# Register fills, the first gated product and the idle matmuls of a sorted mixture-of-experts block with an FP4 feed-forward

### What is the reference?

```python
x = x + xattn(_layernorm(x), token_ids, ctx, ctx, ctx)   # Wg = Wu = Wd = ctx, 4 experts of 256x256
x = x + ffn(_layernorm(x), gate, up, down)               # FP4 weights, 2048x256 each

# xattn, for each expert e:
g = silu(einsum('bsd,fd->bsf', h, Wg[e])); u = einsum('bsd,fd->bsf', h, Wu[e])
y = einsum('bsf,df->bsd', g * u, Wd[e])
out = where(expert_ids == e, y, out)

# ffn:
gate = xt @ dequant(gate_w).T;  up = xt @ dequant(up_w).T
out = (gelu_tanh(gate) * up) @ dequant(down_w).T
# dequant: two 4-bit codes per int, a table of 16 values, one scale for 32 values
```

### Which lines change?

VectorE's and ScalarE's tile numbers are worked out in smaller portions at other places. gated(0) stands ahead of ln_stats(2). gather(4) stands ahead of inv_std(1). The loads of the second part of the FP4 codes wait for the gathers of tiles 0 to 5 instead of tile 3. On GpSimd the second part of the scales and dequant_gu(1) come ahead of dequant_d(0), and inv_std(5) behind it. The three keep_warm calls with 9, 3 and 4 matmuls are gone. copy_item_a(3) comes ahead of copy_item_h(4), and decode_d(1) moves from before the low parts of h into the first pair of the feed-forward.

```diff
@@ -240,9 +240,10 @@
 
             load_codes(0, 0, EARLY)
             load_scales(0, 0, EARLY)
-            sp.wait_ge(s_x[3], 16)
+            for j in range(6):
+                sp.wait_ge(s_x[j], 16)
             load_codes(1, EARLY, NPAIR // 2)
-            for j in range(CT, TT):
+            for j in range(6, TT):
                 sp.wait_ge(s_x[j], 16)
             sp.dma_start(d_sc[:, :, :], down_s.rearrange("(h p) b -> p h b", p=P)).then_inc(s_dsc, 16)
             sp.wait_ge(src_ps, 1)
@@ -303,11 +304,13 @@
                 nc.gpsimd.indirect_dma_start(out, bass.IndirectOffsetOnAxis(ap=src[:, j:j + 1], axis=0),
                                              x_sb[:, j * D:(j + 1) * D], None).then_inc(s_out[j], 16)
 
-            def dequant_gu(g):
+            def dequant_gu(g, reused=False):
 
 
                 pool.wait_ge(gu_codes, g + 1)
                 for m in range(2):
+                    if reused:
+                        pool.wait_ge(w_ps, m + 1)
                     nc.gpsimd.tensor_tensor(
                         gu_nat[:, m, :, :].rearrange("p i (b c) -> p (i b) c", c=BLOCK),
                         gu_code[:, 256 * m:256 * (m + 1)].bitcast(fp8).rearrange("p (b c) -> p b c", c=BLOCK),
@@ -342,15 +345,15 @@
                 pool.wait_ge(s_gusc[part], 32)
                 for m in range(2):
                     shift_scales(gu_sc[:, m, first:end, :].rearrange("p g b -> p (g b)"))
-                pool.wait_ge(scales_ok, 5 if part else 2)
+                pool.wait_ge(scales_ok, 4 if part else 2)
 
             gather(0)
             gather(1)
             gather(2)
             inv_std(0)
             gather(3)
+            gather(4)
             inv_std(1)
-            gather(4)
             gather(5)
             gather(6)
             inv_std(2)
@@ -359,14 +362,14 @@
             dequant_gu(0)
             inv_std(3)
             inv_std(4)
-            inv_std(5)
+            shift_gu_scales(1, EARLY, NPAIR)
+            dequant_gu(1, True)
             pool.wait_ge(s_dsc, 16)
             shift_scales(d_sc[:, :, :].rearrange("p h b -> p (h b)"))
-            pool.wait_ge(scales_ok, 3)
+            pool.wait_ge(scales_ok, 5)
             dequant_d(0)
+            inv_std(5)
             inv_std(6)
-            shift_gu_scales(1, EARLY, NPAIR)
-            dequant_gu(1)
             for t in range(NPAIR):
                 if 0 < t < LATE:
                     dequant_gu(t + EARLY)
@@ -568,12 +571,9 @@
             pe.wait_ge(code_ok, 1)
             code = pe.value_load(item_code[0:1, 0:1], min_val=0, max_val=E ** ITEMS - 1)
             expert = [first_column(nc.tensor, code, i) for i in range(ITEMS)]
-            keep_warm(9)
             transpose_item_h(0)
-            keep_warm(3)
             pe.wait_ge(cT_ok, 4)
             item_in(0)
-            keep_warm(4)
             transpose_item_h(1)
             transpose_a(0)
             item_in(1)
@@ -712,14 +712,15 @@
 
             act.wait_ge(code_ok, 1)
             code = act.value_load(item_code[0:1, 0:1], min_val=0, max_val=E ** ITEMS - 1)
-            copy_c(0, 0)
-            copy_c(0, 1)
-            tile = [tile_number(nc.scalar, code, i) for i in range(CT)]
-            copy_c(1, 0)
-            copy_c(1, 1)
+            tile = [0]
+            for half in range(2):
+                for kt in range(KT):
+                    copy_c(half, kt)
+                    n = len(tile)
+                    tile += [tile_number(nc.scalar, code, i) for i in (n, n + 1)]
             normalise_item(0)
+            tile += [tile_number(nc.scalar, code, i) for i in range(len(tile), ITEMS)]
             copy_item_h(0)
-            tile += [tile_number(nc.scalar, code, i) for i in range(CT, ITEMS)]
             normalise_item(1)
             normalise_item(2)
             silu(0)
@@ -740,8 +741,8 @@
             normalise_item(7)
             normalise_item(8)
             silu(3)
+            copy_item_a(3)
             copy_item_h(4)
-            copy_item_a(3)
             normalise_item(9)
             normalise_item(10)
             normalise(0, 0)
@@ -941,16 +942,17 @@
             dve.wait_ge(s_gupk[0], 32)
             decode_gu(0)
             ln_stats(0)
-            tile = [tile_number(nc.vector, code, i) for i in range(CT)]
+            tile = [tile_number(nc.vector, code, i) for i in range(3)]
             ln_shift(0)
             ln_stats(1)
             plan_masks()
             ln_shift(1)
+            tile += [tile_number(nc.vector, code, i) for i in range(3, 5)]
+            gated(0)
             ln_stats(2)
-            tile += [tile_number(nc.vector, code, i) for i in range(CT, ITEMS)]
-            gated(0)
             ln_shift(2)
             ln_stats(3)
+            tile += [tile_number(nc.vector, code, i) for i in range(5, ITEMS)]
             gated(1)
             residual1(0)
             ln_stats(4)
@@ -975,8 +977,6 @@
             ln_stats(6)
             gated(4)
             ln_shift(6)
-            dve.wait_ge(d_nat_ok, 1)
-            decode_d(1)
             for kt, psum in enumerate((ps_h, ps_w)):
                 lo_h(0, kt, psum)
             gated(5)
@@ -1002,7 +1002,7 @@
                 if last:
                     for kt, psum in enumerate((ps_h, ps_w)):
                         lo_h(1, kt, psum)
-                elif not first:
+                else:
                     decode_d(t + 1)
                 multiply(2 * t + 1, 1)
                 if early:
```

### What does the profiler show before the change?

The page is one execution under the profiler, slowest core; times in us unless marked ns, Lnnn a source line. Parts: engine busy times, 40 slices in busy tenths (PEclk is TensorE's granted clock), DMA queues, the critical chain, the costliest instruction groups (busy, mean ns, idle before and its releaser), DMA issues.

```text
span 207.4 us, 3153 instructions
## 1 busy us (share of the span) xinstructions
PE 186.3 (90%) x1059; PEld 158.7 (77%) x1059; DVE 107.3 (52%) x241; ACT 78.1 (38%) x138; POOL 92.6 (45%) x116
## 2 busy tenths in 40 slices
PE   4783399798999999999999999999999999999950
PEld 1641388686888888888888888888888888888840
DVE  3752348769568789888898834231121112111150
ACT  2333256558343646343434344323223232323210
POOL 6665810053065756646464732265523422243233
PEclk9999589999999999999999999999999999999995
DMA  5336195000000000000000000000000000000002
GB/s 171 111 77 227 30 260 179 0 2 0 5 0 0 3 0 0 0 3 0 0 0 3 0 2 0 3 25 25 25 28 0 0 0 0 3 0 0 0 25 76
DMA packets 6781, 6.67 MB, mean 32 GB/s; under 512 B 2928, under 2 KB 6000, under 8 KB 6768
## 3 DMA queue, kind: packets, MB, share of 16 engines
q1 hardware_dynamic: 6000, 4.40, 7.1%
q0 software_dynamic: 768, 2.10, 3.4%
HBM read 5.44 MB, written 1.05 MB: 31 GB/s over the span
## 4 chain that ended last, share of the span: by engine, by line
PE 83%; DVE 5%; DMA 4%; POOL 3%; issue 2%; DVEq 1%; POOLq 1%; ACT 1%; ACTq 0%
PE bank L395 44%; PE bank L522 22%; PE bank L442 4%; PE bank L466 4%; DMA x_sb<-in_x,src 4%; PE bank L488 3%; PE bank L499 2%; POOL out_x L303 1%; POOL x_sb L297 1%; PE bank L454 1%; PE bank L404 1%; PE bank L431 1%; DVEq L190 1%; DVE d_pk L833 1%; POOLq L38 1%
## 5 line engine op out<-in xcount | busy, mean ns | idle before, releaser
L329 POOL TENSOR_TENSOR prod_lo<-prod,prod_hi 128x512 fp32r<-128x512 f32 x31 | 40.4, 1303 | 61.5 <-ACT prod_hi L630 61.5
L395 PE MATMUL bank<-hT_hi,wgu_hi 128*128 128x512 f32 x128 | 51.4, 401 | 0.4 <-DVE hT_lo L801 0.4
L991 DVE TENSOR_TENSOR prod<-act_sb,bank 128x512 f32<-128x512 f32 x31 | 21.3, 686 | 57.3 <-PE bank L395 57.2
L395 PE MATMUL bank<-hT_hi,wgu_lo 128*128 128x512 f32 x128 | 50.6, 396 | 0.0
L395 PE MATMUL bank<-hT_lo,wgu_hi 128*128 128x512 f32 x128 | 50.5, 395 | 0.0
L691 ACT ACTIVATE act_sb<-bank 128x512 f32<-128x512 f32 x32 | 19.2, 599 | 41.9 <-PE bank L395 41.9
L522 PE MATMUL bank<-wd_hi,prod_hi 128*128 128x256 f32 x128 | 33.0, 291 | 0.0
L522 PE MATMUL bank<-wd_lo,prod_hi 128*128 128x256 f32 x128 | 31.9, 281 | 0.0
L630 ACT ACTIVATE prod_hi<-prod 128x512 fp32r<-128x512 f32 (+1 forms) x33 | 20.3, 619 | 28.4 <-DVE prod L991 27.0
L395 PEld LDWEIGHTS bank<-hT_hi,wgu_lo 128*128 128x128 f32 x128 | 24.1, 188 | 5.8
L395 PEld LDWEIGHTS bank<-hT_hi,wgu_hi 128*128 128x128 f32 x128 | 24.1, 188 | 5.4 <-DVE hT_lo L801 0.8
(11 more groups left out here) (101 smaller groups left out, 221.6 us busy)
## 6 DMA issues: line engine op xcount, KB each, us to landing
ctx_sb<-in_ctx SPq DMA_DIRECT2D x2, 512.0 KB, 4.3
d_pk<-in_L_ffn_down_W_packed SPq DMA_DIRECT2D x1, 1024.0 KB, 5.6
gu_pk<-in_L_ffn_gate_W_packed SPq DMA_DIRECT2D x1, 512.0 KB, 6.5
gu_pk<-in_L_ffn_up_W_packed SPq DMA_DIRECT2D x1, 512.0 KB, 7.5
gu_pk<-in_L_ffn_gate_W_packed SPq DMA_DIRECT2D x1, 384.0 KB, 3.1
gu_pk<-in_L_ffn_up_W_packed SPq DMA_DIRECT2D x1, 384.0 KB, 4.7
gu_pk<-in_L_ffn_gate_W_packed SPq DMA_DIRECT2D x1, 128.0 KB, 4.5
gu_pk<-in_L_ffn_up_W_packed SPq DMA_DIRECT2D x1, 128.0 KB, 4.4
```

The costliest lines, as they stand in the source:

```text
L329: nc.gpsimd.tensor_tensor(prod_lo[:, 1 - u, :], prod_sb[1 - u][:, :], prod_hi[:, 1 - u, :].bitcast(fp32), ALU.subtract).then_inc(i_lo_ok, 1)
L395: mm = nc.tensor.matmul(psum, w, m, start=first and n == 0, stop=last and n == 3 * len(terms) - 1, skip_group_check=True)
L991: tt(prod_sb[1 - u][:, :], act_sb[:, u, :], ps_up[u][:, :], ALU.mult).then_inc(inter_ready, 1)
```

### What were the times without the change?

| | before |
|---|---|
| time, median of 3 runs | 209.33 us (208.96 to 210.23) |
| the profiled execution's own time | 209.52 us |
| its span in the profile | 207.4 us |
| mean granted TensorE clock | 0.969 of full |
| busy, share of the span | PE 90%, PEld 77%, DVE 52%, POOL 45%, ACT 38% |

### Faster or slower?

Faster: a run takes 2.8% less time than it did.

The changed kernel takes 203.50 us (median of 4 runs, 202.90 to 204.66) against 209.44 us (4 runs, 208.96 to 210.23) for the kernel before: ratio 0.972, 95% interval 0.966 to 0.978. The profiled execution took 203.0 us, its span is 200.9 us (before 209.52 and 207.4), so the span is 6.5 us shorter. A run that lies over 1.5% above the fastest of its kernel is left out of the ratios: 209.78 us of the kernel before with VectorE's head alone, and 206.25 and 206.93 us of the changed kernel with the late moves undone, whose trace is that of the 206.25 us run.

The account below looks back on a forecast made before the run. The prediction took TensorE's nearly gapless stretch from 24 us to set the time, so it must begin sooner. Gains of 5.0 + 0.8 + 0.3 - 1.0 = 5.1 us gave 204.2 us, range 202.2 to 207.4.

Parts of the forecast that it names:

- The first product: First gated product on VectorE: predicted near 17.5 us after silu(0) ends near 17.1, its transposes starting 6.4 us sooner.
- The second: Second gated product, gated(1): predicted to start near 23.7 us, behind the last six tile numbers, 2.4 us.
- tiles 5 and 6: Before gated(1): these tiles were predicted still to land near 20.5 us, with their statistics taking 0.8 us.
- The lead there: At gated(1), where TensorE waits: the 6.4 us lead was predicted to shrink to about 5 us.
- Putting the copy of item 3's product ahead of the other: copy_item_a(3) first: predicted to take about 0.8 us of the 1.18 us wait at 40.61 us.
- Moving the decode out of the way: decode_d(1) leaves the way of the last low part: predicted to save about 0.3 us.
- 1.0 us was taken off for contention and small waits: Deduction of 1.0 us from the summed gain, for new small waits and contention.
- both waits before the first product: Before the first gated product, VectorE waited 3.55 us for tile 4, then spent 2.76 us on seven tile numbers.
- so items 3 and 4 follow in time: Tile 4's gather moves up some 1.9 us from 15.52 into idle GpSimd time; bulk loads stay behind tile 5.
- the three gains: Lead at gated(1) 5.0 us, copy_item_a(3) first 0.8 us, and decode_d(1) moved 0.3 us.
- the clock would fall earlier: TensorE without idle products: clock falls earlier, but dense work following sooner should bring it back near 21 to 22 us.
- The rival forecast: Gap before gated(1) halves the clock for 12 us more, losing 6 us; with a late tile 212 us; slower 0.06.

### Why the prediction came out right, and where its reasons were off

**The main cause.** The kernel became 5.9 us faster because tile 4, the fifth tile of sorted rows, no longer comes late to VectorE, and because the first gated product no longer waits behind this tile and behind seven tile numbers in VectorE's list. The larger part is the tile. With the gather of tile 4 moved ahead and the bulk load of the FP4 codes put behind the gathers, and nothing else changed, the kernel before took 206.15 instead of 210.11 us (ratio 0.982). The new head of VectorE's list alone gave 0.993, both together 0.975, and the whole change 0.972. In the profiled executions the first gated product starts 6.28 us sooner, the second 5.36 and the first feed-forward matmul 6.76.

**The sum: right in most terms.** Foretold was 204.2 us, with 202.2 to 207.4; measured were 203.50 us. The first product was put at 17.5 us and ran at 17.22. The second was put at 23.7 and ran at 23.16, behind a wait of 2.35 us for six tile numbers, where 2.4 had been expected. The forecast had tiles 5 and 6 land near 20.5 us; their statistics ran at 19.64 without a wait for them, which is where the half microsecond comes from. The lead there was put at about 5 us and is 5.36. Putting the copy of item 3's product ahead of the other was to save 0.8 us; the wait before its matmuls fell from 1.18 to 0.25 us. Moving the decode out of the way was to save 0.3 us. The two moves alone, on the kernel before, gave a ratio of 0.995, which is 1.1 us of 210. One term has no support: 1.0 us was taken off for contention and small waits, and none is to be seen, for at the first feed-forward matmul the lead is 6.76 us and at the end of the span still 6.5. The medians differ by 5.9 us and not by 6.5, as the profiled execution was one of the two faster of four runs. Without that deduction the three gains add to 6.1 us, and the forecast would have been 203.2 us.

**What the reasons had out of proportion.** The prediction named both waits before the first product, but it gave no share to either, began its account of the changed kernel with VectorE's order and told of the gather's move as a side condition ("so items 3 and 4 follow in time"). The runs make the gather the larger part. A lead at the first product is worth only what the second product keeps of it. With VectorE's new order alone, the first product started 5.2 us sooner, the second 2.66 us and the feed-forward 1.54 us, because tile 4 was still used only at 20.58 us and the six numbers (2.34 us) stood behind the statistics that followed. With the gathers and the bulk load alone, the first product started only 3.33 us sooner, but the second 3.68 and the feed-forward 3.36. Neither part needs the other: their two ratios multiply to the 0.975 that both gave together.

**The bulk load.** With the bulk load issued at 15.90 us, beside tile 4's gather, the tile was used 4.36 us after the gather's start, and 3.00 us after it where the load was issued at 19.02. Over all eleven kernels the gather took 4.3 to 5.3 us to land where the load was issued beside it, and 2.9 to 3.0 us where it was not. The Trainium skill, page "Trainium Kernel Development and Optimization", section "Key Constraints", says that transfers issued from different engines' queues run on the same 16 DMA engines and interleave. This case's traces fit that. How much of the gain is the gather's earlier start (1.96 us) and how much its shorter way was not tried apart.

**The idle matmuls.** It was foretold that the clock would fall earlier and be back near 21 to 22 us, and that this would cost nothing that counts. Putting the 16 matmuls back into the changed kernel gave 203.01 us (ratio 0.967, 0.965 to 0.970, against 0.966 to 0.978 without them), and taking them alone out of the kernel before gave a ratio of 1.000 (0.997 to 1.002). So they were no part of the gain, as forecast; whether giving them up costs the half percent between the first two ratios stays open. When the clock comes back differs from run to run. In the changed kernel's profiled execution full speed was back by 18.86 us, when eight matmuls took 1.99 us, sooner than foretold. In that of the changed kernel with its two late moves undone, which has the same TensorE list up to there, the same eight took 3.78 us, and the clock stood at 0.50 until 22 us. The rival forecast was that the clock would stay at half and cost 6 us. Its condition was met there in part, its price not: the second product started 0.13 us later and that run took 206.25 us. The slow matmuls of the second stage cost so little because VectorE's six numbers hold the second product until about 23.2 us anyhow.

**Left open.** ScalarE's earlier tile numbers were not run alone. They show in the trace: the normalisation of items 1 and 2 waits for the shift of their tiles and no longer on "issue", and the two gated products come at 17.22 and 23.16 us where the gathers and VectorE's head without them gave 17.77 and 23.71. That is an estimate of half a microsecond for them, which the intervals here do not resolve. Nor was the new order on GpSimd run alone, with the second part of the scales and the next dequantisation ahead of the down projection's. With the late moves added to the two main parts, the ratios multiply to 0.970 against 0.972 for the whole, so these two can carry little together.

### What carries over to other kernels?

When an in-order engine's list is reordered, follow the lead to the next two or three points where engines meet: 5.2 us won at the first product were 1.5 us at the feed-forward as long as the next tile came late. Before a queue of small gathers that the critical path needs, look for a bulk load issued beside them: putting it behind made nothing wait for its data here and was, with the earlier gather, the largest part of the gain. Scalar instructions that work out addresses cost about 0.4 us for each number on VectorE (seven in 2.76 us, six in 2.35); put them where the engine would wait anyhow, and in portions no larger than the next step needs.

### What did the runs show that was not expected?

In the profiled execution of the changed kernel the clock column says 1.00 throughout the first 50 us, but the matmuls of item 0 take twice their time. The changed kernel first, then the kernel with the idle matmuls put back (timeline, the transposes and then the four products of item 0):

```profile
13.04 0.69 PE L434 MATMUL bank<-ident,h_sb 128*128 128x128 f32 x2 [2.70 <-ACT h_sb L638]
...
14.43 2.07 PE L445 MATMUL bank<-cT,item_hT 128*128 x4 [0.70 <-ACT item_hT L646]
```

```profile
13.65 0.38 PE L434 MATMUL bank<-ident,h_sb 128*128 128x128 f32 x2
...
14.71 1.13 PE L445 MATMUL bank<-cT,item_hT 128*128 x4
```

2.07 against 1.13 us for the same four matmuls is a factor of 1.8, close to that between the two levels, 1.2 and 2.4 GHz; TensorE had had no work from 10.4 to 13.0 us. Two other traces settle it. In the changed kernel with its late moves undone the same four took 2.07 us, and there the column says 0.50 from 13 to 16 us. In the kernel before without its idle matmuls they took 2.07 us as well, with 0.62 in the column. The Trainium skill, page "TensorE: Matmul & The Clock Gate", section "Seeing it yourself", warns that the trace's clock events have been seen to be unreliable and wants them cross-checked; this trace agrees. The durations of equal matmuls are the safer reading.

The runs of one kernel also differ by where the clock falls. With the idle matmuls back, four runs of the changed kernel lay within 0.28 us of each other (202.85 to 203.13), with mean granted clocks from 0.987 to 0.992. Without them they lay within 1.76 us: 202.90 and 203.00 us at 0.976 and 0.987, 203.99 and 204.66 us at 0.964 and 0.962. With the late moves undone five runs spread from 203.18 to 206.93 us, the two slowest at 0.958. Idle matmuls are no guarantee: the kernel before with VectorE's new head kept them and spread from 206.41 to 209.78 us over ten runs. In its profiled run TensorE has waits from 22.3 to 26.6 us, and the clock stands at 0.51 in the 26 to 28 us window. That such stretches make the spread is argued from single traces and not shown.
